# Attention and routed experts on eight cores: the row sums' factor applied later, the maxima after the projections, expert blocks from two halves of the list in turn

### Which function is being tuned?

```python
# layer norm -> causal attention (16 heads of 128) -> out projection, residual
qkv = layernorm(x) @ W_qkv.T                     # x: 4 x 4096 x 2048
scores = q @ k.T * HEAD_DIM ** -0.5, masked above the diagonal
x = x + (softmax(scores) @ v) @ W_out.T
# layer norm -> two of 8 experts per token, and a shared one, residual
n = layernorm(x).reshape(-1, 2048)
topk_vals, topk_idx = top_k(n @ gate_w.T, 2);  w = softmax(topk_vals)
y  = sum over the token's two experts e of w[e] * ((silu(n @ Wg[e]) * (n @ Wu[e])) @ Wd[e])
y += (silu(n @ sWg) * (n @ sWu)) @ sWd           # M = 512 per expert, 1024 shared
x = x + y
```

### Which lines change?

Three things. The factor on `acc` is applied ahead of the second exponential of a chunk only in the last chunk of a unit; in the other chunks it is applied ahead of the last exponential. The two small matmuls of the maxima move into a function that TensorE calls after the slot's projection piece. The expert blocks are walked as block 0 of the list, the first of its second half, block 1, and so on; results are stored under the list's numbers. The table of token numbers, formerly copied from the constants, is computed by small VectorE operations.

```diff
--- before.py
+++ after.py
@@ -37,6 +37,12 @@
 
 
 END = "the end"
+
+
+def list_block(b, n):
+
+
+    return np.where(b % 2 == 0, b // 2, (n + 1) // 2 + b // 2)
 
 
 class Sem:
@@ -579,6 +585,20 @@
             if diag:
                 ins = E.matmul(ps[:, 0:128], ident_bf[:], mask_bf[:], start=False, stop=True)
             ins.then_inc(*sc_pe.tick(s))
+        if not opens_chunk(s - LAV):
+            values_pe(E, s - LAV)
+        b = s - LAV - 3
+        if b in unit_no:
+            n = unit_no[b]
+            E.wait_ge(*sum_bf.at(n))
+
+            if last_max(s, 3) is not None:
+                E.wait_ge(*mx_nb.at(last_max(s, 3)))
+            if last_max(s, 2) is not None:
+                E.wait_ge(*mx_dve.at(("b", last_max(s, 2))))
+            E.matmul(bank6[:], ones_bf[:], accb[:], start=True, stop=True).then_inc(*sum_pe.tick(n))
+
+    def maxima_pe(E, s):
         if s - 1 in chunk_no:
             n = chunk_no[s - 1]
             E.wait_ge(*mx_dve.at(("a", n)))
@@ -595,18 +615,6 @@
                 E.wait_ge(*sum_rd.at(sums_before(s)))
             E.matmul(bank6[:, 128:129], ones1[:], mgb[:], start=True,
                      stop=True).then_inc(*mx_pe.tick(("b", n)))
-        if not opens_chunk(s - LAV):
-            values_pe(E, s - LAV)
-        b = s - LAV - 3
-        if b in unit_no:
-            n = unit_no[b]
-            E.wait_ge(*sum_bf.at(n))
-
-            if last_max(s, 2) is not None:
-                E.wait_ge(*mx_nb.at(last_max(s, 2)))
-            if last_max(s, 1) is not None:
-                E.wait_ge(*mx_dve.at(("b", last_max(s, 1))))
-            E.matmul(bank6[:], ones_bf[:], accb[:], start=True, stop=True).then_inc(*sum_pe.tick(n))
 
     def opens_chunk(a):
         return 0 <= a < nB and blocks[a][3] % KC == 0
@@ -633,7 +641,7 @@
 
     def sums_before(s):
 
-        done = [n for n, b in enumerate(unit_end) if b + LAV + 3 < s]
+        done = [n for n, b in enumerate(unit_end) if b + LAV + 3 <= s]
         return done[-1] if done else None
 
     def slot_dve(E, s):
@@ -730,7 +738,8 @@
             E.wait_ge(*sum_rd.last())
             E.activation(rec[:], rec[:], AF.Exp, bias=0.0, scale=-1.0).then_inc(*sum_rc.tick(n))
         e = s - LE
-        if 0 <= e < nB and blocks[e][3] % KC == 1 and blocks[e][3] > KC:
+        if (0 <= e < nB and blocks[e][3] > KC
+                and blocks[e][3] % KC == (1 if chunks[chunk_of[e]][5] else KC - 1)):
 
             n = chunk_of[e]
             E.wait_ge(*mx_al.at(n))
@@ -908,6 +917,7 @@
             slot_pe(E, s)
             for piece in per_slot.get(s, ()):
                 proj_pe(E, piece)
+            maxima_pe(E, s)
             if opens_chunk(s - LAV):
                 values_pe(E, s - LAV)
 
@@ -1234,7 +1244,9 @@
         m1, m2 = m1s[:, t * 8:(t + 1) * 8], m2s[:, t * 8:(t + 1) * 8]
         if t == 0:
             E.wait_ge(*const_ld[3].at("rc"))
-            E.tensor_copy(tid_sb[:], rc_sb[:, 96 + MAX_BLK:96 + MAX_BLK + nQT]).then_inc(*v_own.tick())
+            for k in range(nQT):
+                E.tensor_scalar(tid_sb[:, k:k + 1], pcol, float(k * 128), None, ALU.add).then_inc(
+                    *v_own.tick())
         E.wait_ge(*lg_pe.at(t))
         E.tensor_copy(lg, banks[2][:, 0:8]).then_inc(*lg_dve.tick(t))
         E.wait_ge(*lg_dve.last())
@@ -1457,7 +1469,8 @@
         store_sh(E, LAST)
         for i in range(NT5):
             E.wait_ge(*y_dve.at((i, 3)))
-            E.dma_start(out=yb_s[i * 128:(i + 1) * 128, :], in_=yst[i % 3][:]).then_inc(
+            at = 2 * int(list_block(i // 2, NBK)) + i % 2
+            E.dma_start(out=yb_s[at * 128:(at + 1) * 128, :], in_=yst[i % 3][:]).then_inc(
                 *y_st[i % 3].tick(i, by=16))
 
     def s5_tensor(E, turn):
@@ -1713,6 +1726,7 @@
 def route_constants(role):
 
     own = (ROLE_TILES[role][1] - ROLE_TILES[role][0]) * 128
+    nbk = (2 * own + NEXP * (RB - 1)) // RB
     e = np.arange(NEXP)
     p = np.arange(128)[:, None]
     row = np.concatenate([
@@ -1720,8 +1734,9 @@
         NEXP - e,
         np.arange(16) * RB,
         (e[None, :] < e[:, None]).reshape(-1),
-        np.arange(MAX_BLK)]).astype(np.float32)
-    rows = (np.arange(2 * MAX_BLK)[None, :] * 128 + p).astype(np.float32)
+        list_block(np.arange(MAX_BLK), nbk)]).astype(np.float32)
+    tiles = 2 * list_block(np.arange(2 * MAX_BLK) // 2, nbk) + np.arange(2 * MAX_BLK) % 2
+    rows = (tiles[None, :] * 128 + p).astype(np.float32)
     return np.ascontiguousarray(np.concatenate(
         [np.tile(row, (128, 1)), rows, p.astype(np.float32)], axis=1))
```

### What did one profiled run look like?

One profiled execution on the slowest core, in us unless ns is written; L12 is line 12 of the kernel. 1 busy time (PEld: TensorE's weight loads), 2 busy tenths in 40 slices (PEclk: granted clock), 3 DMA queues, 4 the chain that ended last, 5 costly groups with the idle time before them and its releaser, 6 DMA issues.

```text
span 3686.2 us, 63419 instructions; the slowest of 8 cores (3222.3 to 3686.2 us)
## 1 busy us (share of the span) xinstructions
PE 2965.5 (80%) x14545; PEld 1301.8 (35%) x14545; DVE 1881.7 (51%) x5584; ACT 1659.3 (45%) x2843; POOL 1735.7 (47%) x1667
## 2 busy tenths in 40 slices
PE   3687888878888888888888887855899788887798
PEld 2333333333333333333333333321344344443343
DVE  5646566556556565565565655655444222222245
ACT  3446566555565555565555655554022222221100
POOL 0026666666666666666666666666001322221111
PEclk9799999999999999999999999965899899998899
DMA  5510222222222222222323232050866589997586
GB/s 180 183 41 10 50 44 34 43 40 42 42 44 38 44 37 42 42 42 41 43 39 44 38 44 33 4 100 22 210 136 139 223 299 319 318 346 233 185 334 251
DMA packets 89262, 405.12 MB, mean 110 GB/s; under 512 B 12192, under 2 KB 33840, under 8 KB 63808
## 3 DMA queue, kind: packets, MB, share of 16 engines
q0 software_dynamic: 45408, 255.08, 29.0%
q1 hardware_dynamic: 43488, 145.88, 12.2%
HBM read 430.85 MB, written 135.88 MB: 154 GB/s over the span
## 4 chain that ended last, share of the span: by engine, by line
PE 40%; POOL 26%; issue 13%; ACT 8%; DMA 5%; DVE 4%; another core or an unknown queue 1%; ACTq 1%; POOLq 1%; DVEq 0%; SPq 0%
POOL acc L775 13%; PE bank L531 12%; POOL acc L771 6%; POOL acc L780 6%; ACT pp L747 6%; PE bank L1143 5%; PE bank L1019 5%; PE bank L1030 4%; DMA xr<-hn_s,xids 4%; PE bank L1489 3%; PE bank L625 3%; PE bank L576 2%; PE bank L1624 2%; DVE sc L650 2%; PE tbank L439 1%
## 5 line engine op out<-in xcount | busy, mean ns | idle before, releaser
L650 DVE TENSOR_SCALAR_CACHE_REDUCE sc<-bank 128x512 f32<-128x512 f32 (+1 forms) x1344 | 887.6, 661 | 866.9 <-PE bank L576 435.5
L531 PE MATMUL bank<-xnt,wsl 128*128 128x512 bf16 x4864 | 1295.5, 393 | 10.8 <-ACT xnt L446 10.8
L747 ACT ACTIVATE pp<-sc,nb 128x512 bf16<-128x512 f32 (+1 forms) x1344 | 885.6, 686 | 15.6 <-DVE nb L679 10.0
L775 POOL TENSOR_TENSOR acc<-acc,pp 128x512 f32<-128x512 f32 (+3 forms) x768 | 818.6, 1066 | 152.1 <-ACT acc L738 44.5
L625 PE MATMUL bank<-pp,v 128*128 128x512 bf16 (+1 forms) x1344 | 524.9, 391 | 220.5 <-ACT pp L747 206.7
L531 PEld LDWEIGHTS bank<-xnt,wsl 128*128 128x128 bf16 x4864 | 459.6, 100 | 518.8 <-issue 86.7
L771 POOL TENSOR_TENSOR acc<-pp 128x512 f32<-128x512 bf16 x288 | 332.3, 1154 | 609.6 <-ACT pp L747 385.8
L738 ACT ACTIVATE acc<-acc,al 128x512 f32<-128x512 f32 x288 | 207.8, 721 | 707.1 <-POOL acc L780 648.0
L576 PE MATMUL bank<-q,k 128*128 128x512 bf16 (+1 forms) x1344 | 520.9, 388 | 0.0
L780 POOL TENSOR_TENSOR acc<-acc,acc 128x512 f32<-128x512 f32 x240 | 303.9, 1266 | 51.0 <-POOL acc L775 51.0
L625 PEld LDWEIGHTS bank<-pp,v 128*128 128x128 bf16 x1344 | 134.4, 100 | 367.7 <-issue 279.8
(11 more groups left out here) (162 smaller groups left out, 3152.3 us busy)
## 6 DMA issues: line engine op xcount, KB each, us to landing
xt<-x_seq SPq DMA_DIRECT2D x44, 1024.0 KB
yb_s<-yst SPq DMA_DIRECT2D x38, 1024.0 KB
wsl<-wqkv_t POOLq DMA_DIRECT2D x48, 512.0 KB, 5.8
wgc<-wg POOLq DMA_DIRECT2D x32, 512.0 KB, 5.4
wuc<-wu POOLq DMA_DIRECT2D x32, 512.0 KB, 5.2
wdc<-wd POOLq DMA_DIRECT2D x32, 512.0 KB, 6.3
h_s<-xt SPq DMA_DIRECT2D x12, 1024.0 KB, 12.3
ht<-h_s SPq DMA_DIRECT2D x12, 1024.0 KB
```

Source lines behind the costliest of these rows:

```text
L531: ins = E.matmul(banks[gn % 2][:], wsl[w_buf(h, kind)][:, i * 128:(i + 1) * 128], xnt[:, i * nTT * 128 + n * 512: i * nTT * 128 + (n + 1) ...
L650: E.tensor_scalar(sc[s % NS][:, 0:N], banks[2 + s % 3][:, 0:N], 1.0, None, ALU.mult, ALU.max, accum_out=cm[n % 2][:, col:col + 1]).then_in ...
L747: E.activation(pp[e % NP][:, 0:N], sc[e % NS][:, 0:N], AF.Exp, bias=nb_ap[n % 3][:], scale=1.0).then_inc(*sc_exp.tick(e))
L775: E.tensor_tensor(dst[:, j0 * 128:512], dst[:, j0 * 128:512], pp[a % NP][:, 0:512 - j0 * 128], ALU.add).then_inc(*sum_pl.tick(a))
```

### How long did it take before?

| what | value |
|---|---|
| time, median of 3 (lowest to highest) | 3686.09 us (3676.3 to 3805.24) |
| profiled execution: its own time / its span | 3687.77 us / 3686.2 us |
| spans of the odd cores (role 1) | 3667.8, 3686.2, 3644.9, 3647.2 us |
| spans of the even cores (role 0) | 3278.3, 3307.6, 3230.1, 3222.3 us |
| busy share of the span | PE 80%, DVE 51%, POOL 47%, ACT 45% |
| chain that ended last | PE 40%, POOL 26%, issue 13%, ACT 8%, DMA 5%, DVE 4% |
| chain, GpSimd lines 775, 771, 780 (row sums) | 13%, 6%, 6% of the span |
| chain, DMA xr<-hn_s,xids (rows gathered for the experts) | 4% of the span |

### What was expected?

It took a ScalarE-GpSimd loop to hold attention, with TensorE bounding it once opened. Sum: 3686 - 210 (attention) - 30 (stage 5) = 3446 us, 8 in 10 between 3350 and 3560.

### What happened to the run time?

The edit saved 8.6% of the run time.

The changed kernel takes 3366.14 us (median of 9 runs) against 3685.29 us for the kernel before (10 runs). The ratio is 0.914, with a 95% interval of 0.9125 to 0.9154.

A forecast was written before the change was run, and what follows sets the result against it.

The forecast's parts named there:

- a loop across two engines: Attention: ScalarE's factor waits for GpSimd to close the previous chunk, 264.9 us in 1000; moving the factor opens the loop.
- The maxima: Attention: they cost TensorE another 63.1 us in 1000; behind a projection piece that wait is mostly covered.
- attention, 210 us predicted: Attention, about 2170 us: with the loop open TensorE bounds it, and it gains about 210 us.
- The length: Attention takes about 2170 us of the odd cores' span, holding about 1790 us of TensorE's work.
- 35 us more: Attention: 35 us left for unit ends, the waits that stay and a slightly lower clock.
- TensorE's busy time: Attention: about 1790 us of TensorE work, with only a slightly lower clock allowed for.
- The share: Attention: TensorE 93% busy, as stage 4 shows at a clock of 0.96, which would give 1925 us.
- stage 5, 30 us predicted: Stage 5: alternating halves roughly halves weight loads where DMA is 0.92 busy; 30 us taken.
- The rival: Attention: late maxima add about 0.98 us to each of 336 chunks, ending near 3776 us; slower by over 2%: 0.02.

### Why was the prediction right, and which of its terms were off?

**The main cause, as predicted: a loop across two engines opened.** Attention's pace was set by ScalarE scaling the row sum, exponentiating, GpSimd adding and closing the chunk, and ScalarE scaling again. The forecast read it from ScalarE's wait for GpSimd's closing add, 264.9 us in 1000, and from no engine being over 83% busy. With the factor's condition changed alone the kernel took 3424 us instead of 3686, and the stage behind attention began 253 us earlier. The loop can be added up from the operations of full width on core 1 of the kernel before, 1000 to 2000 us:

```profile
L738 ACT ACTIVATE acc<-acc,al 128x512 f32<-128x512 f32 x122 | 88.0, 721 | 289.5 <-POOL acc L780 264.7 <-POOL acc L775 24.8
L747 ACT ACTIVATE pp<-sc,nb 128x512 bf16<-128x512 f32 x509 | 348.6, 709 | 6.4 <-DVE nb L679 4.2 <-POOL acc L775 1.3 <-issue 0.2
L771 POOL TENSOR_TENSOR acc<-pp 128x512 f32<-128x512 bf16 x122 | 140.7, 1153 | 256.3 <-ACT pp L747 154.6 <-DVE accb L708 101.7
L775 POOL TENSOR_TENSOR acc<-acc,pp 128x512 f32<-128x512 f32 x265 | 306.6, 1157 | 49.9 <-ACT acc L738 19.6 <-POOL acc L771 0.7
L780 POOL TENSOR_TENSOR acc<-acc,acc 128x512 f32<-128x512 f32 x102 | 129.1, 1266 | 22.0 <-POOL acc L775 22.0
```

With the factor ahead of the second exponential the loop is the factor, one exponential, the first add, two more adds and the closing add: 0.72 + 0.71 + 1.15 + 2 x 1.16 + 1.27 = 6.17 us for four blocks. The closing adds come 6.85 us apart, so that 0.7 us a turn go to gaps between operations. (The mean over all widths, 1.07 us for an add, would make the sum too small: a chunk that passes through this loop has full width.) Ahead of the first exponential the loop is 0.71 us longer: the closing adds came 7.46 us apart, and the stage behind attention began 163 to 166 us later (240 chunks x 0.71 us is 170). Ahead of the third it is 5.0 us, or 5.7 with the same gaps, but the closing adds came 6.11 us apart and the time was that of the change's place, so there something else held: TensorE is 89% busy, 5.4 of the 6.11 us, and stands 0.4 us a chunk for the maxima (68.3 us for 161 chunks). The effect thus follows the loop's length and stops where TensorE becomes the limit.

The last head shows the same without any change to the kernel. It has no projections left to do, so TensorE's work in it is small, and yet it took as long as the others. Core 3 of the kernel before, the first fifteen heads and then the last (PE, PEld, DVE, ACT, POOL busy us, PEclk, DMA share, GB/s):

```profile
229.00:2413.00 2184.00, 1797.19 (x8403) 760.68 (x8403) 1295.80 (x4402) 1289.22 (x2283) 1422.79 (x1344) 0.97 0.24 37
2413.00:2559.00 146.00, 82.98 (x232) 25.66 (x229) 85.77 (x292) 73.53 (x128) 98.86 (x97) 0.56 0.38 76
```

That is 146 us a head in both, with TensorE busy 82% of the time in the first and 57% in the second.

**The maxima: right that they count, for a reason the sum did not separate.** The forecast had TensorE's wait for them, 63.1 us in 1000, mostly covered. Moved alone they gave nothing (ratio 0.9995, 0.9955 to 1.0035): the wait came back ahead of the values, 118.9 us in 1000 instead of 75.7, and the closing adds stayed 6.86 us apart. Moved after the factor they gave 59 us of attention on one core and 53 on another, 55 us of the kernel's time, and the closing adds went from 6.11 to 5.78 us. The two parts are not a sum; the second has its price only once the first has made TensorE the limit.

**The term that was mis-sized: attention, 210 us predicted and 305 measured.** The same two stretches of the changed kernel on core 3, and the first fifteen heads with the factor alone:

```profile
229.00:2130.00 1901.00, 1723.99 (x8404) 753.34 (x8404) 1325.88 (x4403) 1302.36 (x2284) 1434.92 (x1346) 1.00 0.27 43
2130.00:2254.00 124.00, 74.97 (x230) 23.59 (x228) 84.39 (x292) 71.26 (x126) 98.70 (x96) 0.66 0.47 89
```

```profile
229.00:2185.00 1956.00, 1740.46 (x8396) 748.60 (x8395) 1295.17 (x4400) 1291.54 (x2283) 1434.16 (x1346) 1.00 0.26 42
```

- The length. The forecast took attention for about 2170 us with 1790 us of TensorE work. The score matmuls run from 228.8 to 2558.5 us, 2330 us; 2184 us and 1797 us of work are the first fifteen heads. The last head was left out of the length, and it gained 22 us (146 to 124). For the fifteen heads the forecast's own steps (the work at 93% busy, and 35 us more) give 1967 us, 217 gained; they took 1901, 283 less.
- TensorE's busy time, which the forecast kept as it was but for a slightly lower granted clock within the 35 us. It fell from 1797 to 1724 us for the same matmuls, and by the same steps that is 78 us more. The clock did not fall but rise, from 0.97 to 1.00; 1.00 is the upper of its two levels, 2.4 GHz, all the time. The Trainium skill, in "TensorE: Matmul & The Clock Gate", Part 1, says that activity releases the throttle. By that rule filling TensorE's gaps raises its clock; the trace agrees, 0.97 to 1.00. Not all of the 73 us is the clock: with the factor alone the clock is 1.00 as well and the busy time 1740 us, so that 57 us come together with the clock (3% of 1797 is 54) and 16 at the same clock, with the place of the maxima.
- The share. TensorE came to 90.7% busy and not 93%, which with the 35 us counted in takes 12 us back.

The steps add up: 210 + 7 (the length and work of fifteen heads) + 22 + 78 - 12 = 305 us. Taken off the forecast of 3446 us, the missing 95 us leave 3351, a single us above the lower end of the range; that the measured 3366 lies further inside is luck, since the term for stage 5 was off the other way.

**The term that was too large: stage 5, 30 us predicted.** The kernel with both parts of attention and the old block order took 3368.69 and 3371.74 us, and the whole change 3360.03 to 3375.71: the halves give it about 4 us, which is not clear of the noise. With nothing else changed they gave 25 us (10 to 40), near the 30 that were forecast. The loads did fall, the slowest core moving 354.80 MB instead of 405.12. The step that failed, as far as the runs show, was pricing this stage apart from attention, and by one core's waits. Rows of two cores show how differently the stage waits. The changed kernel, waits of TensorE from 2600 to 3110 us, core 1, which ended last in this execution (in most others core 3 did, which waits much like it: 34.5 and 25.4 us):

```profile
PE bank L1502 <- DVE yst L1522: 42.9, 19, 3.4
PE tbank L445 <- DMA xr<-hn_s,xids: 25.6, 1, 25.6
```

and core 5:

```profile
PE tbank L445 <- DMA xr<-hn_s,xids: 36.0, 4, 25.3
PE tbank L445 <- ACT xtt L452: 1.8, 2, 1.0
PE bank L1502 <- ACT tdfs L452: 0.9, 1, 0.9
PE bank L1502 <- DVE yst L1522: 0.4, 2, 0.3
```

Core 5 had waited for gathered rows, 57.6 us in the kernel before (2900 to 3440 us) and 73.1 with both parts of attention but the old order (2600 to 3180 us):

```profile
PE tbank L439 <- DMA xr<-hn_s,xids: 57.6, 11, 12.0
```

```profile
PE tbank L445 <- DMA xr<-hn_s,xids: 73.1, 16, 20.7
```

With the halves it waits 36.0, and the core ends 64 us earlier than without them (3301.8 against 3365.4 us). Core 1 waits in front of VectorE's copies of the results, 42.9 us, and had 45.1 us of that without the halves and 33.0 in the kernel before: this wait does not shrink with the loads. It took 3352.6 to 3367.4 us with the halves and 3359.4 and 3363.4 without. Why the halves gave the slowest cores some 20 us with the old attention and next to nothing with the new one was not found. What these copies wait for stays open too: by the program each set of them waits for the store of three tiles before, and the profile names a queue outside its records for 15.5 us of VectorE's idle time there, but only for 3.4 us in the kernel without the halves, where TensorE's wait was as long. It was not tried.

**On core 5 part of the halves' use is to take back what the faster attention costs.** From its first out projection to its end core 5 needed 1063 us in the kernel before, 1089 with both parts of attention and the old order, and 1024 with the whole change. In the kernel before, core 4, its partner, ended stage 5 at 2898.0 us and core 5 began its results at 2936.6. With both parts of attention and the old order the two overlap (core 4 to 2905.1, core 5 from 2629.9), and core 5's results took 522 us (2629.9 to 3151.6) instead of 503 (2936.6 to 3439.8); with the factor alone, where they overlap as well, they took 530 (2686.2 to 3215.8). With the halves they take 461 (2630.4 to 3091.0). The overlap and the longer time stand side by side in the traces; that one causes the other was not tested.

**The rival** was that the late maxima would enter the loop and cost one projection piece a chunk, with an end near 3776 us. Moved alone, they delayed the stage behind attention by 4 to 12 us, and not by 329, and the closing adds stayed 6.86 us apart, after 6.85: they did not lengthen the loop. By the program two slots lie between the maxima and the values.

### What carries over to other kernels?

Where no engine is full, look for a wait that comes once per turn of a loop in the program (here 102 times in 1000 us, at 2.6 us) and add up the operations from one such wait to the next, with the durations of the shape that passes there and not a mean over shapes. If they come near the time of a turn (here 6.17 of 6.85 us), moving the operation that closes the loop later in its engine's order shortens the turn by what no longer stands between, but only until the busiest engine's own work is longer than the loop. A stretch in which the busiest engine has less to do and which takes as long all the same (here the last head) says that this engine does not set the pace. A wait on the engine that will be the limit next has no price until the loop is open, so price the parts in order, not as a sum. Take a stage's length from the first and last start of its own matmuls, and read a stage's waits on the core that ends last.

### What did the runs show of the hardware that was not expected?

- The mean granted clock of TensorE rose as its gaps were filled: from 1000 to 2000 us on core 1 it was 0.97 at a busy share of 78.1% and of 82.3%, 0.98 at 80.9%, and 1.00 at 89.0% and 90.6%, in the same kind of work. With the rise, 57 us of 1797 us of TensorE's busy time went.
- TensorE's busy time for the same matmuls also fell at an unchanged clock: over the first fifteen heads it was 1740 us with the factor alone and 1724 us with the maxima moved as well, both at 1.00. Busy time is thus no fixed amount of work that a share can simply be divided into.
- In stage 5 of the same program cores 1 and 3 had TensorE waiting 42.9 and 34.5 us for the copies of the results, and cores 5 and 7, on the other die, 0.4 and 0.2. Each of the four has a sequence of its own, with other tokens to each expert, so that die and data are not told apart here.
